# Node activations computed in the last stage, edge activations kept on chip, VectorE operands in PSUM: a two-layer graph network on one core

## The chip, the cores and the metric

The kernel runs on one core of one Trainium2 chip. A core has TensorE (matrix products and transposes, output in PSUM), VectorE, ScalarE, GpSimd and SyncE, which work in parallel and meet at semaphores. Bulk data go through DMA queues that SyncE, ScalarE and GpSimd feed. The metric is the device time of one execution in microseconds, from the first to the last instruction with what lies around them.

## The reference

`x` is 50,000 nodes by 128 features in float32; there are 25,000 edges, sorted by their target. Cut to what matters:

```python
h = relu(layernorm(x))
# layer 0
msg = relu(concat(h[src], h[dst], w) @ W1 + b1) @ W2 + b2
agg = segment_max(msg, dst)                     # 0 where a node has no edge
x1  = x + relu(concat(h, agg) @ U1 + c1) @ U2 + c2
# layer 1
h   = relu(layernorm(x1))
# self loops: deg = 1 + number of incoming edges
agg = segment_sum(h[src'] @ W * dinv[src'] * dinv[dst'], dst') + bias
a   = where(agg >= 0, agg, 0.01 * agg)
y   = (a - mean(a, nodes)) * rsqrt(var(a, nodes) + 1e-5) * gamma + beta
out = x1 + y
```

## The kernel before

Nodes go in 98 tiles of 512 (128 partitions, four rows of 128 features each), edges in 49 blocks of 512. Each step `i` of each stage handles edge block `i` and node tiles `2i` and `2i+1`; `d` numbers the two tiles, `k = i % 4` the ring buffer. `steps` writes the first steps out, runs a loop of four steps a turn, and writes the last 13 out. Every engine has its own program per stage; its order within a step is fixed by hand in that engine's `step`, and `back(n, ...)` means the block n steps earlier. Between two stages all engines meet.

**Stage A** (to about 905 us) gathers rows of `x`, computes layer 0 and writes four tables to DRAM: `x1_d` and `h_d` by node (`h` is relu of the layer norm of x1), `xe_d` and `he_d` by edge block, for the targets. Targets' `h` is scattered into `h_d` too; nodes with edges are overwritten with their edge results.

**Stage B** (913 to 1241 us). GpSimd gathers `h_d` rows of the sources (L1102). ScalarE takes their absolute value (L1217). TensorE transposes and subtracts the targets' rows (L1270, L1271) into PSUM, VectorE scans along the edges (L1132), multiplies by the share 1/degree (L1140), and TensorE multiplies by `W` (L1252). Node tiles are loaded, transposed (L1260), passed through ScalarE (L1226) and multiplied by `W` (L1283). ScalarE copies both kinds of products with the bias to SBUF (`ms` L1203, `hn` L1234), and VectorE's `leaky` forms max(0.01 v, v) from that one tile (L1143) and then its statistics (L1148). For the first 36 blocks the results, 256 KB each, are stored to `act_d` (two a step) and `acte_d` from ScalarE's queue (L1213, L1207); the results of the last 13 blocks stay in SBUF (`kept_tile`).

**Stage C** (1242 us to the end). From the statistics VectorE and ScalarE form `scale` and `shift` per feature (L1369 to L1388). Then for each block: SyncE loads activations (`oa`, L1348; not for the last 13 blocks) and rows of x1 (`ox`, L1351), ScalarE applies scale and shift (L1424), TensorE transposes back (L1440), VectorE adds x1 (L1401, two node tiles into `oo`, the edge tile into `hn`), ScalarE's queue stores the node tiles to the output (L1416), and GpSimd, once these stores have landed, scatters the edge tile over it (L1329, four DMAs of 128 rows each, behind a copy of their indices, L1319). The output rows of nodes with edges come from the scatter. VectorE's edge sum waits until the scatter of four blocks earlier has landed (`o_put`).

`hold` is GpSimd's and VectorE's wait together with a count of it:

```python
        def hold(eng, signal, value):
            if not isinstance(value, int) or value > 0:
                eng.wait_ge(signal, value)
                eng.sem_inc(s_held, 1)
```

## Time and profile before

| | us |
|---|---|
| median of three runs (lowest, highest) | 1584.18 (1577.07, 1584.21) |
| profiled execution: its time, its span | 1587.09, 1585.5 |
| VectorE busy in the span | 958.2 |
| ScalarE busy | 943.0 |
| GpSimd busy | 1027.9 |
| TensorE busy | 1135.8 |

The profile is of one execution. Busy time leaves out waits and the issue of DMAs. A duration printed for one instruction overlaps the next one's start a little on VectorE, ScalarE and TensorE, so a sequence is read from start to start. The idle time in square brackets stands before the instruction, with what ended it.

### The profile page before, as it was taken

Reading aid. Unit: us, or ns where it says so; the run is one execution under the profiler, and the core shown is the slowest. Engines: PE = TensorE matmul, PEld = TensorE weight load, DVE = VectorE, ACT = ScalarE, POOL = GpSimd, SP = SyncE. Lnnn points to the kernel's source line nnn. Section 1 sums busy time; section 2 is a strip of 40 time slices with the busy share of each in tenths; the row PEclk is TensorE's granted clock in tenths of the full one; section 3 lists DMA queues with packets and bytes.
Section 4 is the critical chain, followed back from the end, with each engine's and each line's share of the span. In section 5 each row is a group of like instructions: output and inputs, shape, how many; then the busy total and the mean of one; then the engine's idle time right before and its main releaser. Section 6 shows DMA issues by size and latency. Waiting matters only on the chain. (4 is left out here: it accounts for less than half of the span.)

```text
span 1585.5 us, 25153 instructions
## 1 busy us (share of the span) xinstructions
PE 1135.8 (72%) x4920; PEld 718.8 (45%) x4920; DVE 958.2 (60%) x2375; ACT 943.0 (59%) x1963; POOL 1027.9 (65%) x1041
## 2 busy tenths in 40 slices
PE   1398888888888888888888368888898555444440
PEld 0255445454554545544544245555566333333330
DVE  3486676676676676676675347888898632232320
ACT  0487777787777777777777435555555444333330
POOL 2657677677677767767763476777886166666665
PEclk9999989989989989989989779999999755555555
...
GB/s 70 110 171 158 183 188 160 178 201 161 180 199 167 177 201 170 172 205 172 173 193 122 141 282 332 366 369 377 366 347 226 243 403 405 369 349 306 234 215 41
DMA packets 202023, 359.93 MB, mean 227 GB/s; under 512 B 36188, under 2 KB 40479, under 8 KB 201977
## 3 DMA queue, kind: packets, MB, share of 16 engines
...
HBM read 209.56 MB, written 157.51 MB: 232 GB/s over the span
## 5 line engine op out<-in xcount | busy, mean ns | idle before, releaser
L302 POOL DMA_INDIRECT xg<-in_x,get_idx x392 | 397.4, 1014 | 155.0 <-issue 110.7
L684 POOL DMA_INDIRECT h_d<-he,put_idx x196 | 194.3, 991 | 155.0 <-DMA h_d<-h1n 105.8
L1102 POOL DMA_INDIRECT xg<-h_d,get_idx x196 | 233.7, 1192 | 84.6 <-issue 73.4
L1329 POOL DMA_INDIRECT out_x<-hn,put_idx x196 | 190.8, 974 | 133.2 <-issue 96.9
L922 ACT ACTIVATE hn<-xn,nb,rs 128x128 f32<-128x128 f32 x392 | 160.5, 485 | 0.0
L893 ACT ACTIVATE h1n<-x1n,nb,rs 128x128 f32<-128x128 f32 x392 | 155.5, 481 | 1.7 <-DVE nb L768 1.7
L1401 DVE TENSOR_TENSOR hn<-bank,xg 128x512 f32<-128x512 f32 x49 | 33.9, 691 | 190.0 <-DMA out_x<-hn,put_idx 186.4
L1044 PE MATMUL bank<-ident,xg 128*128 128x128 f32 x196 | 50.7, 408 | 129.4 <-ACT hg L922 117.7
L1270 PE MATMUL bank<-ident,xg 128*128 128x128 f32 x392 | 82.6, 294 | 75.7 <-ACT xg L1217 75.7
L1032 PE MATMUL bank<-tn,u1a 128*128 128x512 f32 x196 | 127.0, 782 | 0.0
L1234 ACT ACTIVATE hn<-bank,biasc 128x512 f32<-128x512 f32 x98 | 67.3, 687 | 87.4 <-PE bank L1283 87.4
L997 PE MATMUL bank<-u,zn 128*128 128x128 f32 x784 | 113.5, 288 | 0.0
L1440 PE MATMUL bank<-ident,ze 128*128 128x128 f32 x196 | 53.1, 425 | 82.1 <-DVE hn L1401 71.2
L796 DVE TENSOR_TENSOR x1n<-bank,xn 128x512 f32<-128x512 f32 x98 | 67.8, 692 | 70.5 <-PE bank L997 41.1
L997 PEld LDWEIGHTS bank<-u,zn 128*128 128x128 f32 x784 | 94.8, 191 | 22.2 <-issue 22.2
L1440 PE MATMUL bank<-ident,hs 128*128 128x128 f32 x196 | 53.7, 428 | 69.9 <-ACT hs L1424 69.8
L1270 PEld LDWEIGHTS bank<-ident,xg 128*128 128x128 f32 x392 | 61.7, 198 | 85.2 <-ACT xg L1217 71.7
L1044 PEld LDWEIGHTS bank<-ident,xg 128*128 128x128 f32 x196 | 32.6, 203 | 138.7 <-issue 135.5
L1283 PE MATMUL bank<-tn,wg 128*128 128x512 f32 x196 | 94.0, 603 | 0.2 <-ACT tn L1226 0.2
L1424 ACT ACTIVATE hs<-hd,shift,scale 128x512 f32<-128x512 f32 x36 | 29.2, 812 | 102.2 <-PE bank L1440 49.8
L788 DVE TENSOR_TENSOR xe<-bank,xg 128x512 f32<-128x512 f32 x49 | 33.9, 692 | 84.6 <-PE bank L997 84.6
L922 ACT ACTIVATE hg<-xg,nb,rs 128x128 f32<-128x128 f32 x196 | 80.1, 481 | 0.6 <-DVE nb L837 0.6
...
## 6 DMA issues: line engine op xcount, KB each, us to landing
xn<-in_x SPq DMA_DIRECT2D x98, 256.0 KB, 4.1
x_d<-x1n SPq DMA_DIRECT2D x98, 256.0 KB
h_d<-h1n ACTq DMA_DIRECT2D x98, 256.0 KB, 2.4
h1n<-h_d SPq DMA_DIRECT2D x98, 256.0 KB, 5.8
out_x<-zn ACTq DMA_DIRECT2D x98, 256.0 KB, 6.3
act_d<-zn ACTq DMA_DIRECT2D x72, 256.0 KB, 5.0
keepb<-pen_d SPq DMA_DIRECT2D x49, 256.0 KB, 5.5
xe_d<-xe SPq DMA_DIRECT2D x49, 256.0 KB, 4.4
```

Of the source, the lines that this page charges most:

```text
L302: g.indirect_dma_start(out=xg[k][:, j * D:(j + 1) * D], out_offset=None, in_=x[:, :], in_offset=bass.IndirectOffsetOnAxis(ap=get_idx[k][:, ...
L684: g.indirect_dma_start(out=h_d[:, :], in_=he[k][:, j * D:(j + 1) * D], out_offset=bass.IndirectOffsetOnAxis(ap=put_idx[k][:, j:j + 1], axi ...
L893: last = s.activation(h1n[k4][:, row], x1n[k4][:, row], ACT.Relu, bias=nb1[k2][:, m:m + 1], scale=rs1[k2][:, J + m:J + m + 1])
L922: last = s.activation(to[:, j * D:(j + 1) * D], of[:, j * D:(j + 1) * D], ACT.Identity, bias=nb0[k % 2][:, m:m + 1], scale=rs0[k % 2][:, J ...
L997: last = mm(to[:, j * D:(j + 1) * D], of[:, j * P:(j + 1) * P], u2[:, :], start=False, stop=j == J - 1)
L1032: mm((BN, BM)[d][:, :], u1a[:, :], tn[d][:, :], start=True, stop=True).then_inc(a_npre, 1)
L1044: last = tr(BT[n][:, j * P:(j + 1) * P], tile[:, j * D:(j + 1) * D], ident[:, :])
L1102: g.indirect_dma_start(out=xg[k][:, j * D:(j + 1) * D], out_offset=None, in_=h_d[:, :], in_offset=bass.IndirectOffsetOnAxis(ap=get_idx[k][ ...
L1270: mm(to, xg[k][:, row], ident[:, :], start=True, stop=False)
L1283: mm(BN[d][:, :], wg[:, :], tn[d][:, :], start=True, stop=True).then_inc(b_nw, 1)
L1329: g.indirect_dma_start(out=out[:, :], in_=hn[k][:, j * D:(j + 1) * D], out_offset=bass.IndirectOffsetOnAxis(ap=put_idx[k][:, j:j + 1], axi ...
L1440: last = tr(bank[(3 * k + n) % 6][:, j * D:(j + 1) * D], oy[n][k % 2][:, j * P:(j + 1) * P], ident[:, :])
```

## The change

Stage B no longer writes node activations anywhere: they are computed there for the statistics alone, and `act_d` is gone. Edge activations of all 49 blocks stay in SBUF (`acte`), so nothing is stored in stage B. To make room, the buffers that only stage A uses are released. Stage A saves scale and bias of each node row's layer norm in `ln_t`.

In stage B the product of the edge block with `W` comes before the multiplication by the share, which VectorE now does from PSUM to PSUM (`BE`, the eighth bank). ScalarE writes 0.01 v + 0.01 bias to SBUF, and VectorE's `leaky` forms max(v + bias, that) with v read from PSUM. The orders within a step of TensorE (the edge product ahead of the node products) and VectorE (the edge activation ahead of the node activations) change, and so do the waits.

In stage C node activations are computed anew from the rows of x1 that are loaded there anyway: VectorE applies the saved scale and bias to the rows (`node_rows`), TensorE transposes them (`forward`), ScalarE takes relu (`hidden`), TensorE multiplies by `W` (`times_w`), ScalarE and VectorE form the leaky activation (`biased`, `leaky`), ScalarE scale and shift (`outputs`), TensorE transposes back (`backward`), VectorE adds x1 (`add_rows`). The node stores move from ScalarE's to SyncE's queue, which issues store and load by turns, and GpSimd waits for both node stores of a step at once.

The diff, cut to its core:

```diff
         def edge_relu(i, k, h):
+            wait(dve, a_nb1, i + 1)
+            v.tensor_copy(ln_t[:, cols(i, 4 * J)], rs1[k % 2][:, J:5 * J]).then_inc(a_ln, 1)
             wait(dve, a_hq, i + 1)
             v.tensor_scalar(he[k][:, :], he[k][:, :], 0.0, None, ALU.min).then_inc(a_he, 1)
...
-spare = xn + xe + x1n
-kept = spare + [sb(f"kept{n}", [P, G]) for n in range(3 * KEPT - len(spare))]
-def kept_tile(i, n):
-    return kept[3 * (i - (EG - KEPT)) + n] if isinstance(i, int) and EG - KEPT <= i < EG else None
+acte_loop = sb("acte", [P, LOOP_END * G])
+acte_rest = [sb(f"acte{n}", [P, G]) for n in range(EG - LOOP_END)]
+def acte(i):
+    if not isinstance(i, int):
+        return acte_loop[:, bass.ds(i * G, G)]
+    return acte_loop[:, i * G:(i + 1) * G] if i < LOOP_END else acte_rest[i - LOOP_END][:, :]
...
         def scan_step(i, k, h):
             wait(dve, b_tr, i + 1)
             wait(dve, b_mask[k], 32 * h + 32)
+            wait(dve, b_w, i - 1)
             wait(dve, b_scan, i)
             v.tensor_tensor_scan(
                 scan[k % 2][:, :], keepb[k][:, :], BS[k % 2][:, :],
...
         def degree_step(i, k, h):
-            wait(dve, b_scan, i + 1)
-            wait(dve, b_w, i - 1)
-            v.tensor_tensor(ze[k % 2][:, :], scan[k % 2][:, :], hd[k][:, :], ALU.mult).then_inc(b_wd, 1)
-        def leaky(to, of):
-            return v.scalar_tensor_tensor(out=to[:, :], in0=of[:, :], scalar=SLOPE, in1=of[:, :],
-                                          op0=ALU.mult, op1=ALU.max)
+            wait(dve, b_w, i + 1)
+            wait(dve, b_act, i)
+            v.tensor_tensor(BE[:, :], BW[:, :], hd[k][:, :], ALU.mult).then_inc(b_wd, 1)
+        def leaky(to, of, of_slope):
+            return v.scalar_tensor_tensor(out=to, in0=of[:, :], scalar=biasc[:, :], in1=of_slope[:, :],
+                                          op0=ALU.add, op1=ALU.max)
...
         def node_activation(i, k, h):
...
                 wait(dve, b_nb, 2 * i + d + 1)
-                if not kept_tile(i, d):
-                    wait(dve, b_an[2 * k2 + d], 16 * fill2(k, h))
-                leaky(nodes[d], hn[2 * k2 + d]).then_inc(b_nact, 1)
...
+                leaky(zn[2 * (k % 2) + d][:, :], BN[d], hn[2 * (k % 2) + d]).then_inc(b_nact, 1)
+        def edge_activation(i, k, h):
             wait(dve, b_we, i + 1)
-            if not kept_tile(i, 2):
-                wait(dve, b_ae[k2], 16 * fill2(k, h))
-            leaky(edges, ms[k2]).then_inc(b_act, 1)
+            leaky(acte(i), BE, ms[k % 2]).then_inc(b_act, 1)
...
         def step(i, k, h):
             if there(back(1, i, k, h)[0]):
                 scan_step(*back(1, i, k, h))
             if there(back(2, i, k, h)[0]):
+                edge_activation(*back(2, i, k, h))
                 node_activation(*back(2, i, k, h))
             if there(back(1, i, k, h)[0]):
                 degree_step(*back(1, i, k, h))
             if there(back(2, i, k, h)[0]):
-                activation(*back(2, i, k, h))
+                all_statistics(*back(2, i, k, h))
             if there(back(-3, i, k, h)[0]):
                 place_sources(*back(-3, i, k, h))
...
         def edge_bias(i, k, h):
-            wait(act, b_w, i + 1)
+            wait(act, b_wd, i + 1)
             wait(act, b_act, i - 1)
-            s.activation(ms[k % 2][:, :], BW[:, :], ACT.Identity, bias=biasc[:, :]).then_inc(b_we, 1)
-        def store_edges(i, k, h):
-            wait(act, b_act, i + 1)
-            act.dma_start(block_rows(acte_d, i), zr[k % 2][:, :]).then_inc(b_ae[k % 2], 16)
-        def store_nodes(i, k, h):
-            for d in range(2):
-                k4 = 2 * (k % 2) + d
-                wait(act, b_nact, 2 * i + d + 1)
-                act.dma_start(block_rows(act_d, 2 * i + d), zn[k4][:, :]).then_inc(b_an[k4], 16)
+            s.activation(ms[k % 2][:, :], BE[:, :], ACT.Identity, bias=biasc_slope[:, :],
+                         scale=SLOPE).then_inc(b_we, 1)
...
                     s.activation(hn[2 * (b[1] % 2) + d][:, :], BN[d][:, :], ACT.Identity,
-                                 bias=biasc[:, :]).then_inc(b_nb, 1)
-            if there(back(2, i, k, h)[0]) and not kept_tile(back(2, i, k, h)[0], 0):
-                store_nodes(*back(2, i, k, h))
-                store_edges(*back(2, i, k, h))
...
+                                 bias=biasc_slope[:, :], scale=SLOPE).then_inc(b_nb, 1)
...
         def times_w(i, k, h):
-            wait(pe, b_wd, i + 1)
-            wait(pe, b_we, i)
-            mm(BW[:, :], wg[:, :], ze[k % 2][:, :], start=True, stop=True).then_inc(b_w, 1)
+            wait(pe, b_scan, i + 1)
+            wait(pe, b_wd, i)
+            mm(BW[:, :], wg[:, :], scan[k % 2][:, :], start=True, stop=True).then_inc(b_w, 1)
...
             if there(i):
                 edge_rows(i, k, h)
             if there(back(1, i, k, h)[0]):
+                times_w(*back(1, i, k, h))
                 for d in range(2):
                     wait(pe, b_nrelu, 2 * (i - 1) + d + 1)
-                    wait(pe, b_nb, 2 * (i - 1) + d - 1)
+                    wait(pe, b_nact, 2 * (i - 1) + d - 1)
                     mm(BN[d][:, :], wg[:, :], tn[d][:, :], start=True, stop=True).then_inc(b_nw, 1)
-                times_w(*back(1, i, k, h))
-        steps(pe, EG, step, 4, KEPT)
+        steps(pe, EG, step, 4, EG - LOOP_END)
         step(EG, EG % 4, EG // 4)
...
+BT, BM, BY = bank[0:2], bank[2:4], bank[4:8]
+ox = [xg[n // 2][:, (n % 2) * G:(n % 2 + 1) * G] for n in range(8)]
+oxe = he
+hr = h1n
+ua = ms
+oy = [scan, keepb[0:2], ze]
...
-            for d in range(2):
-                hold(g, o_st[2 * (k % 2) + d], 16 * fill2(k, h) + 16)
+            hold(g, o_st[k % 2], 32 * fill2(k, h) + 32)
             for j in range(J):
                 g.indirect_dma_start(
...
     def _(sp):
+        def store(i, k, h, d):
+            wait(sp, o_sum, 3 * i + d + 1)
+            if isinstance(i, int) and 2 * i + d == NG - 1:
+                sp.wait_ge(o_st[k % 2], 32 * fill2(k, h) + 16)
+            sp.dma_start(rows(out, 2 * i + d, D), oo[2 * (k % 2) + d][:, :]).then_inc(o_st[k % 2], 16)
         def step(i, k, h):
-            for n in range(3):
-                if not kept_tile(i, n):
-                    wait(sp, o_y, 3 * (i - 4) + n + 1)
-                    a = block_rows(act_d, 2 * i + n) if n < 2 else block_rows(acte_d, i)
-                    sp.dma_start(oa[n][k][:, :], a).then_inc(o_ld[n][k], 16)
-                wait(sp, o_sum, 3 * (i - 4) + n + 1)
-                r = rows(x1_d, 2 * i + n, D) if n < 2 else block_rows(xe_d, i)
-                sp.dma_start(ox[n][k][:, :], r).then_inc(o_ld[n][k], 16)
-        steps(sp, EG, step, 4, KEPT)
+            for d in range(2):
+                if there(back(4, i, k, h)[0]):
+                    store(*back(4, i, k, h), d)
+                sp.dma_start(ox[2 * k + d], rows(x1_d, 2 * i + d, D)).then_inc(o_x[k], 16)
+            wait(sp, o_sum, 3 * (i - 4) + 3)
+            sp.dma_start(oxe[k][:, :], block_rows(xe_d, i)).then_inc(o_xe[k], 16)
...
         chained(v.tensor_tensor(c["prod"], c["mean"], c["scale"], ALU.mult))
         v.tensor_tensor(c["shift"], betac[:, :], c["prod"], ALU.subtract).then_inc(o_coef, 1)
...
+        def node_rows(i, k, h):
+            k2 = k % 2
+            v.tensor_copy(ln[k2][:, :], ln_t[:, cols(i, 4 * J)]).then_inc(o_ln, 1)
+            wait(dve, o_x[k], 32 * h + 32)
+            wait(dve, o_ln, i + 1)
+            for d in range(2):
+                wait(dve, o_t, 2 * (i - 2) + d + 1)
+                for j in range(J):
+                    row, m = slice(j * D, (j + 1) * D), J * d + j
+                    last = v.tensor_scalar(hr[2 * k2 + d][:, row], ox[2 * k + d][:, row], ln[k2][:, m:m + 1],
+                                           ln[k2][:, 2 * J + m:2 * J + m + 1], ALU.mult, ALU.add)
+                last.then_inc(o_r, 1)
+        def leaky(i, k, h):
+            for d in range(2):
+                wait(dve, o_u, 2 * i + d + 1)
+                v.scalar_tensor_tensor(out=ua[d][:, :], in0=BM[d][:, :], scalar=biasc[:, :], in1=ua[d][:, :],
+                                       op0=ALU.add, op1=ALU.max).then_inc(o_a, 1)
+        def add_rows(i, k, h, part):
+            k2 = k % 2
+            for n in part:
                 wait(dve, o_tr, 3 * i + n + 1)
-                wait(dve, o_ld[n][k], loaded(i, h))
                 if n < 2:
-                    k4 = 2 * (k % 2) + n
-                    wait(dve, o_st[k4], 16 * fill2(k, h))
-                    to = oo[k4]
+                    wait(dve, o_st[k2], 32 * fill2(k, h))
+                    to, of = oo[2 * k2 + n], ox[2 * k + n]
                 else:
                     wait(dve, o_put[k], 64 * h)
-                    to = hn[k]
-                v.tensor_tensor(to[:, :], bank[(3 * k + n) % 6][:, :], ox[n][k][:, :], ALU.add).then_inc(o_sum, 1)
-        steps(dve, EG, step, 4, KEPT)
+                    wait(dve, o_xe[k], 16 * h + 16)
...
+                v.tensor_tensor(to[:, :], BY[(3 * k + n) % 4][:, :], of, ALU.add).then_inc(o_sum, 1)
+        def step(i, k, h):
+            if there(back(1, i, k, h)[0]):
+                leaky(*back(1, i, k, h))
+            if there(back(2, i, k, h)[0]):
+                add_rows(*back(2, i, k, h), (0, 1))
+            if there(back(-1, i, k, h)[0]):
+                node_rows(*back(-1, i, k, h))
+            if there(back(2, i, k, h)[0]):
+                add_rows(*back(2, i, k, h), (2,))
...
         s.activation(small["std"][:, :], small["var"][:, :], ACT.Sqrt, bias=eps_col[:, :]).then_inc(o_std, 1)
         act.wait_ge(o_coef, 1)
+        def hidden(i, k, h):
+            for d in range(2):
+                wait(act, o_t, 2 * i + d + 1)
+                wait(act, o_w, 2 * (i - 1) + d + 1)
+                s.activation(tn[d][:, :], BT[d][:, :], ACT.Relu).then_inc(o_h, 1)
+        def biased(i, k, h):
+            for d in range(2):
+                wait(act, o_w, 2 * i + d + 1)
+                wait(act, o_y, 2 * (i - 1) + d + 1)
+                s.activation(ua[d][:, :], BM[d][:, :], ACT.Identity, bias=biasc_slope[:, :],
+                             scale=SLOPE).then_inc(o_u, 1)
+        def affine(to, of):
+            return s.activation(to[:, :], of, ACT.Identity, bias=small["shift"][:, :],
+                                scale=small["scale"][:, :])
+        def outputs(i, k, h):
+            wait(act, o_tr, 3 * (i - 2) + 3)
+            affine(oy[2][k % 2], acte(i)).then_inc(o_ye, 1)
+            for d in range(2):
+                wait(act, o_a, 2 * i + d + 1)
+                affine(oy[d][k % 2], ua[d][:, :]).then_inc(o_y, 1)
+        def step(i, k, h):
+            if there(back(1, i, k, h)[0]):
+                biased(*back(1, i, k, h))
+            if there(i):
+                hidden(i, k, h)
+            if there(back(1, i, k, h)[0]):
+                outputs(*back(1, i, k, h))
+        steps(act, EG, step, 4, EG - LOOP_END)
+        step(EG, EG % 4, EG // 4)
+    @block.tensor
+    def _(pe):
+        def forward(i, k, d):
+            wait(pe, o_r, 2 * i + d + 1)
+            wait(pe, o_h, 2 * (i - 1) + d + 1)
+            for j in range(J):
+                last = tr(BT[d][:, j * P:(j + 1) * P], hr[2 * (k % 2) + d][:, j * D:(j + 1) * D], ident[:, :])
+            last.then_inc(o_t, 1)
+        def times_w(i, d):
+            wait(pe, o_h, 2 * i + d + 1)
+            wait(pe, o_a, 2 * (i - 1) + d + 1)
+            mm(BM[d][:, :], wg[:, :], tn[d][:, :], start=True, stop=True).then_inc(o_w, 1)
+        def backward(i, k, h, n):
+            if n < 2:
+                wait(pe, o_y, 2 * i + n + 1)
+            else:
+                wait(pe, o_ye, i + 1)
+            wait(pe, o_sum, 3 * i + n - 3)
+            for j in range(J):
+                last = tr(BY[(3 * k + n) % 4][:, j * D:(j + 1) * D],
+                          oy[n][k % 2][:, j * P:(j + 1) * P], ident[:, :])
+            last.then_inc(o_tr, 1)
         def step(i, k, h):
             for n in range(3):
+                if there(back(2, i, k, h)[0]):
+                    backward(*back(2, i, k, h), n)
+                if there(i) and n < 2:
+                    forward(i, k, n)
+            if there(i):
+                for d in range(2):
+                    times_w(i, d)
+        steps(pe, EG, step, 4, EG - LOOP_END)
+        for i in range(EG, EG + 2):
+            step(i, i % 4, i // 4)
 _INPUTS = ["x", "src", "dst", "edge_weight", "L0_gnn_W1", "L0_gnn_b1", "L0_gnn_W2", "L0_gnn_b2", "L0_gnn_U1",
```

## Rows read from the trace of the kernel before

**Rows 1.** Table of stages: stretch, its length, each engine's busy time, clock, DMA share, GB/s

```profile
935.00:1160.00 225.00, 194.35 (x1043) 133.71 (x1042) 191.47 (x312) 122.94 (x208) 166.62 (x141) 0.98 1.02 361
1160.00:1235.00 75.00, 67.21 (x368) 47.49 (x366) 66.86 (x108) 43.88 (x75) 50.74 (x41) 0.98 0.74 250
1262.00:1460.00 198.00, 99.67 (x389) 72.33 (x390) 60.59 (x95) 74.72 (x98) 125.40 (x153) 0.53 1.01 372
1460.00:1540.00 80.00, 39.38 (x156) 29.69 (x156) 24.04 (x39) 28.95 (x39) 50.68 (x64) 0.50 0.70 232
```

**Rows 2.** Costliest groups: busy us and mean ns, then idle time before them

```profile
L1401 DVE TENSOR_TENSOR hn<-bank,xg 128x512 f32<-128x512 f32 x49 | 33.9, 691 | 190.0 <-DMA out_x<-hn,put_idx 186.4
```

**Rows 3.** GpSimd in order of time in stage C: start, length

```profile
1538.17 0.21 POOL L1319 COPY put_idx<-put_t 128x4 int32<-128x4 int32 x1
1539.70 0.98 POOL L1329 DMA_INDIRECT out_x<-hn,put_idx  x1 [1.32 <-issue]
1540.98 0.97 POOL L1329 DMA_INDIRECT out_x<-hn,put_idx  x1 [0.30 <-issue]
...
1544.49 0.21 POOL L1319 COPY put_idx<-put_t 128x4 int32<-128x4 int32 x1
```

**Rows 4.** All scatters of stage C: least, median, greatest ns, first and last start

```profile
L1329 POOL DMA_INDIRECT out_x<-hn,put_idx x196: 965/972/1025, 1261.7 to 1575.2; - x196
```

**Rows 5.** ScalarE's 49 abs of stage B, and idle us and times before them

```profile
L1217 ACT ACTIVATE xg<-xg x49: 620/630/637, 923.9 to 1227.8; 128x512 f32<-128x512 f32 x49
...
  DMA xg<-h_d,get_idx: 44.7, 11
```

**Rows 6.** Order of time in a step of stage B with stores

```profile
1065.61 0.63 ACT L1217 ACTIVATE xg<-xg 128x512 f32<-128x512 f32 x1 [0.91 <-issue]
...
1067.10 0.69 ACT L1203 ACTIVATE ms<-bank,biasc 128x512 f32<-128x512 f32 x1
...
1068.18 1.88 PE L1283 MATMUL bank<-tn,wg 128*128 128x512 f32 x4
...
1070.18 0.69 ACT L1234 ACTIVATE hn<-bank,biasc 128x512 f32<-128x512 f32 x1 [0.17 <-PE bank L1283]
...
1071.37 0.35 ACTq L1207 DMA_DIRECT2D acte_d<-zr  x1
1071.76 0.63 ACT L1217 ACTIVATE xg<-xg 128x512 f32<-128x512 f32 x1 [0.90 <-issue]
```

**Rows 7.** Order of time in a step of stage B without stores

```profile
1222.58 0.62 ACT L1217 ACTIVATE xg<-xg 128x512 f32<-128x512 f32 x1
...
1223.33 1.26 DVE L1143 SCALAR_TENSOR_TENSOR kept<-hn 128x512 f32<-128x512 f32 x2
...
1225.32 1.88 PE L1283 MATMUL bank<-tn,wg 128*128 128x512 f32 x4
...
1227.23 0.69 ACT L1234 ACTIVATE hn<-bank,biasc 128x512 f32<-128x512 f32 x1 [0.17 <-PE bank L1283]
...
1227.82 0.62 ACT L1217 ACTIVATE xg<-xg 128x512 f32<-128x512 f32 x1
```

**Rows 8.** Costliest groups: the scatters of stage A, the gathers of stage B

```profile
L684 POOL DMA_INDIRECT h_d<-he,put_idx x196 | 194.3, 991 | 155.0 <-DMA h_d<-h1n 105.8
L1102 POOL DMA_INDIRECT xg<-h_d,get_idx x196 | 233.7, 1192 | 84.6 <-issue 73.4
```

**Rows 9.** VectorE's product of two SBUF tiles in stage B: ns

```profile
L1140 DVE TENSOR_TENSOR ze<-scan,hd x49: 680/686/693, 929.7 to 1235.2; 128x512 f32<-128x512 f32 x49
```

**Rows 10.** Order of time where the coefficients are ready in stage C

```profile
1249.51 0.81 ACT L1424 ACTIVATE hs<-hd,shift,scale 128x512 f32<-128x512 f32 x1 [0.89 <-DVE shift L1388]
...
1250.37 1.11 PE L1440 MATMUL bank<-ident,hs 128*128 128x128 f32 x4 [13.12 <-ACT hs L1424]
```

**Rows 11.** VectorE in order of time in stage A: the row affine of the edge block

```profile
507.98 1.13 DVE L776 TENSOR_SCALAR he<-xe,st,rse 128x128 f32<-128x128 f32 x4
```

**Rows 12.** DMA issues of 1462 to 1540 us: count, size, median us to landing

```profile
he<-x_d SPq DMA_DIRECT2D x10, 256.0 KB, 5.1
```

126 lines of the change are left out of this document (45 added, 81 removed).

## Prediction, made before the changed kernel was seen

> **What bounds the kernel now.** I read the table of stages first, then the waits of each stage, then the order of time inside one step of stages B and C. The profiled execution took 1587.1 us (span 1585.5); the sum below is made against it. The median of the runs is 1584.2, so 2.9 us are taken off at the end.
>
> The table of stages [rows 1] invites one reading: the DMA engines are busy 1.02 of the time in stage B's stored steps and 1.01 in stage C's, at 361 and 372 GB/s, so the two stages look bound by transfers, and the change removes 36 x 3 tiles of 256 KB twice, once written and once read. The same table shows the stretches that have no such tiles: 250 and 232 GB/s at shares 0.74 and 0.70. If transfers were the bound, the steps there would be far shorter. They are not.
>
> *Stage C.* VectorE idled 186.4 us for the scatter that frees its buffer for the edge sum [rows 2], and GpSimd's step without activation loads is 6.32 us [rows 3]: a small copy, four scatters of 0.97 with 0.30 between them, and the waits and the branch ahead of the first. Over the whole stage, first to last scatter 313.4 us for 48.75 steps [rows 4], it is 6.43. So all of stage C runs at GpSimd's own pace, with or without saturated DMA engines: the saturation costs at most 0.1 us a step.
>
> *Stage B.* From the first to the last use of gathered rows 303.9 us pass for 48 steps, 6.33 each [rows 5]. A stored step goes round like this [rows 6]: ScalarE's abs at 1065.61; TensorE's 16 edge products and then, 2.57 later, the first node product; the second node bias 2.00 after that; then three DMA issues on ScalarE's queue until 1071.72; the next abs at 1071.76. That is 6.15. Where nothing is stored the same round has only the bias between product and abs [rows 7]: 2.74, 1.91 and 0.59, together 5.24. These short steps did not shorten the stage much, because the gathers came late (44.7 us of waits [rows 5]): GpSimd needs 4 x (1.19 + 0.30) = 5.96 us a step at the gathers' mean price [rows 3, 8].
>
> **The change, part by part.**
>
> *Stage A* gets one copy of 16 elements a step, between two VectorE instructions of which the second waits for the first's result. I cost it at 0; lying bare at 0.1 us it would be 5 us. The set-up gains one instruction, 0.2 us.
>
> *Stage B, what goes.* The three DMA issues leave ScalarE's queue: 6.15 − 5.24 = 0.9 us of the round. The gathers lose the VectorE instructions with two SBUF operands; at the price of the scatters of stage A [rows 8] GpSimd's step would fall from 5.96 to 4 x (0.99 + 0.30) = 5.2 us.
>
> *Stage B, what comes.* First, the order on TensorE: the edge product with wg (0.86 us: two products take 1.88 with their overlap [rows 7]) now stands ahead of the two node products. It enters the round abs, edge rows, node products, bias: 2.57 + 0.86 + 2.00 + 0.60 = 6.03, or 5.85 with the shorter distances of rows 7.
> Second, a new round. A node product now waits until VectorE itself has read the node bank (b_nact in place of b_nb); VectorE does that only behind the edge activation; and that waits for ScalarE's edge bias of the same step. From abs to the end of the edge bias it is 2.18 [rows 6]; edge activation and first node activation are 0.60 + 0.69 and a hand-over, 1.33 [rows 7]; then both node products to the bias 2.00, and 0.60 to the next abs: 6.1. With hand-overs I take 6.15. Two rounds of nearly equal length bind where the one with the DMA issues did, and the 0.9 us removed is given back.
> VectorE keeps its nine large instructions; it is busy 191.5 of 225 us [rows 1], 5.4 us a step, and stays below 6.15. An operand in PSUM costs 691 ns [rows 2] against 686 with both in SBUF [rows 9], so 0. An output that VectorE writes to PSUM stands in no row: bounded by 0 and by a second 0.69, which would bring the round to 6.8; I take 0, as the operand is the nearest row.
> The Trainium skill, "VectorE: DVE Perf Modes", section on the TRN2 errata, gives a PSUM source a fixed cost of 120 cycles against 58, an estimate of 65 ns more an instruction. By it the second round would gain two of these, 0.13 us a step and 6 us in all; the rows show 5 ns instead.
>
> Loop steps: 8 turns of four at 4 x 6.15 + 0.2 for the branch, and 16 steps at 6.15: 296.8 against 303.9, **−7 us**. Each 0.1 us of error in the round is 5 us.
>
> *Start of stage C.* Before, the coefficients stood at 1249.5 [rows 10] and the first scatter went at 1261.7 [rows 4]. Now there come behind the coefficients: VectorE's row affine (four tensor_scalar in 1.13 us [rows 11], eight a step), transposes at the low clock (1.11 a group [rows 10]), relu 0.7, two products (3.5, twice the time of rows 7), bias 0.7, leaky 0.7, the next step's relu, three affines (0.8 each [rows 10]), transposes back, the sums with another row affine among them, and the landing of the node stores (5.1, as for a load [rows 12]). Laid out in each engine's order, step 0's edge sum ends near 1266.5 and its first scatter goes near 1268: **+6 us**. Bounds 0 and +12.
>
> *Stage C, per step.* GpSimd drops one of its two store waits. Ahead of the first scatter lie 1.32 us for four waits and a branch [rows 3]; I take 0.1 off, bounds 0 and 0.2. VectorE's eight tensor_scalar a step now share time with the scatters. In stage A, where such instructions also run, a scatter takes 991 ns [rows 8] against 972 here [rows 4]; they are at least twice as dense now, so +0.03 a scatter, +0.12 a step; bounds 0 and what the gathers have more, +0.2 each or 0.8 a step. Together 0: 49 steps keep 6.43, less a little as the loads lighten: **−1**.
> What covers this: VectorE's step is 5 x 0.60 + 8 x 0.28 + 0.1 = 5.3 us [rows 7, 11]; ScalarE's seven instructions at 0.69 to 0.81 at most 5.3 [rows 6, 10]; TensorE's 20 transposes at 0.14 and two products 1.88, 4.7 at the high clock and about twice that at the low one [rows 7, 10]. The load of x1 may start when the sum four steps back is done and is used one step later: three issues of 0.35 [rows 6] and a landing of 5.1 [rows 12], 6.1 us, just under 6.43. If the cover went, each 0.1 us a step would be 5 us.
>
> **Sum:** −7 + 6 − 1 = −2 on 1587.1, so 1585, and 1582 against the median.
>
> **Rivals.**
>
> *The shorter round is kept (faster).* If the rounds of stage B are looser than I make them, TensorE's 5.24 or VectorE's 5.4 becomes the floor and the stage falls by 48 x 0.7 = 33 us, to 1549. For it: steps of 5.24 exist [rows 7]. Against: it needs the edge product out of the round, and it is written ahead of the node products.
> A second way to the same side: the gathers are what binds stage B, and the port comes free; 196 x 0.2 us = 39 us, 1545. Against it: in the stored steps ScalarE waits for nothing of GpSimd's [rows 6]. The Trainium skill, "SBUF — State Buffer", section "Who interferes with whom", says that a VectorE instruction with two SBUF inputs holds up a GpSimd instruction that reads SBUF; the gathers' 1192 ns agrees. I give the two 0.13.
>
> *Stage C leaves GpSimd's pace (slower).* One mechanism: VectorE's row affine waits for x1 rows whose load was freed one step before. It decides from 6.4 us on between a sum and the landing of the load that it frees; at 7.0 it costs 49 x 0.57 = 28 us, 1610. TensorE at its low clock would act alike (9 us a step, 120 us), but a stretch with TensorE busy 86% was granted 0.98, and 0.53 went with 50% [rows 1], so a TensorE that becomes the bound should get its clock back. 0.20 for both.
>
> *Stage B's new round is longer than its parts (slower).* At 6.5 a step, from hand-overs or a dear output to PSUM, it costs 17 us over my sum: 1599. 0.12.
>
> *The forecast*, 0.55, has its own range 1572 to 1594.
>
> **How the numbers follow.** A measurement of this kernel tells 0.5%, 8 us, from no change: 1576 and 1592. Of the forecast 0.12 falls below, 0.36 within, 0.07 above. The faster rivals add 0.13 below. Of stage C's rival 0.02 lies within and 0.18 above; of stage B's 0.04 and 0.08. Faster 0.25, same 0.42, slower 0.33. The range leaves out about 0.1 at each end: 1560 to 1608.
>
> **What the profile after would show.** Right: 6.0 to 6.3 us from abs to abs in stage B, the edge activation waiting for the edge bias in every step, gathers near 1.0 us and GpSimd idle for about 0.9 a step; stage C at 6.3 to 6.5 from copy to copy with VectorE waiting for the scatter; the first scatter 17 to 20 us after the coefficients; DMA shares near 0.7 in both stages. Wrong: steps of 5.3 to 5.6 in stage B; a row affine that waits for a load in each step of stage C; TensorE at the low clock there through the stage.

## The result, and the profile after

The changed kernel takes 1598.9 us (median of four runs, 1596.9 to 1599.9) against 1583.1 for the kernel before on the same chip: ratio 1.0106, 95% interval 1.0078 to 1.0134, slower by 1.1%. The forecast was 1582 and 42% for no change. The profiled executions differ less, 1595.0 against 1585.5 us of span: the one of before was slower than its four timed runs, the one of the changed kernel was the fastest of its own. The places below add up to these 9.5 us; no trace shows where the other 6 of the 15.8 us between the medians lie.

The table of stages of the changed kernel, columns as in [rows 1]:

```profile
935.00:1160.00 225.00, 198.07 (x1037) 127.58 (x1037) 196.22 (x310) 118.02 (x206) 137.60 (x139) 1.00 0.78 242
1160.00:1235.00 75.00, 68.00 (x359) 43.86 (x358) 67.22 (x105) 41.32 (x72) 41.07 (x42) 1.00 0.72 226
1265.00:1460.00 195.00, 151.21 (x809) 97.14 (x808) 180.64 (x469) 152.10 (x237) 119.57 (x145) 1.00 0.78 241
```

The DMA engines are no longer full, the gathers cost 996 ns instead of 1192, and TensorE has its high clock in stage C too. None of this shortened the kernel. The instructions that mark the stages (ScalarE's abs, the statistics' end, the scatters), as in [rows 4, 5]:

```profile
L1202 ACT ACTIVATE xg<-xg x49: 618/620/632, 923.7 to 1231.5; 128x512 f32<-128x512 f32 x49
L1358 DVE BATCH_NORM_AGGREGATE moments<-stats x1: 4136/4136/4136, 1250.0 to 1250.0; 128x2 f32<-128x882 f32 x1
L1307 POOL DMA_INDIRECT out_x<-hn,put_idx x196: 964/971/1101, 1274.9 to 1584.6; - x196
```

Against before: stage B from first to last abs 307.8 instead of 303.9, **+3.9**. From the last abs to the statistics' end 18.5 instead of 14.1 (1227.8 to 1241.9), **+4.4**. From there to the first scatter 24.9 instead of 19.8, **+5.1**. First to last scatter 309.7 instead of 313.5, **−3.8**. Stage A is the same within 0.2.

One step of stage B's loop, in order of time, which answers to [rows 6]:

```profile
1044.37 0.62 ACT L1202 ACTIVATE xg<-xg 128x512 f32<-128x512 f32 x1
...
1045.84 0.70 ACT L1197 ACTIVATE ms<-bank,biasc_slope 128x512 f32<-128x512 f32 x1
...
1046.69 0.75 DVE L1145 SCALAR_TENSOR_TENSOR acte<-bank,biasc,ms 128x512 f32 x1 [0.83 <-ACT ms L1197]
...
1047.36 1.40 DVE L1145 SCALAR_TENSOR_TENSOR zn<-bank,biasc,hn 128x512 f32<-128x512 f32 x2
1048.25 1.96 PE L1262 MATMUL bank<-tn,wg 128*128 128x512 f32 x4 [0.29 <-DVE zn L1145]
...
1050.32 0.69 ACT L1219 ACTIVATE hn<-bank,biasc_slope 128x512 f32<-128x512 f32 x1 [0.17 <-PE bank L1262]
...
1050.90 0.62 ACT L1202 ACTIVATE xg<-xg 128x512 f32<-128x512 f32 x1
```

This is the second round of the prediction, link for link: abs, edge bias, edge activation (VectorE idles 0.83 us for ScalarE), node activation, node product (TensorE idles 0.29 us for VectorE), node bias, abs. It takes 6.53 us in each loop step and 6.34 in each of the written-out ones; the prediction had 6.15. In a written-out step the hand-over from ScalarE's edge bias to VectorE's edge activation is 0.03 us instead of 0.15 (1232.97 + 0.70 to 1233.70):

```profile
1232.97 0.70 ACT L1197 ACTIVATE ms<-bank,biasc_slope 128x512 f32<-128x512 f32 x1
1233.70 0.75 DVE L1145 SCALAR_TENSOR_TENSOR acte<-bank,biasc,ms 128x512 f32<-128x512 f32 x1 [0.71 <-ACT ms L1197]
```

The loop as such is not the reason. In the kernel before, the same hand-over takes 0.03 us in all 36 steps that write to the buffer `zr`, in the loop too; in kernel 8 (below), whose bias and activation are those of the kernel before, it takes 0.14 or 0.15 in the 21 steps of the loop in which VectorE waits for it, and 0.03 outside. One step of each:

```profile
1003.31 0.69 ACT L1203 ACTIVATE ms<-bank,biasc 128x512 f32<-128x512 f32 x1
1004.03 0.69 DVE L1143 SCALAR_TENSOR_TENSOR zr<-ms 128x512 f32<-128x512 f32 x1 [1.10 <-ACT ms L1203]
...
1033.11 0.69 ACT L1200 ACTIVATE ms<-bank,biasc 128x512 f32<-128x512 f32 x1
1033.96 0.69 DVE L1144 SCALAR_TENSOR_TENSOR acte<-ms 128x512 f32 x1 [2.31 <-ACT ms L1200]
```

What differs in this instruction is its output: a fixed buffer before, and after the change a place in `acte` that is computed from the loop's counter. That this costs the 0.12 us fits all three kernels; no experiment changed it alone.

In stage B's tail the same round runs with nothing to overlap it. The last edge product waits 1.30 us for the scan, TensorE loses its high clock (four node products in 3.38 us instead of 1.96; granted clock 1.00 over 1235 to 1240 us, 0.66 over 1240 to 1245), and the last activations follow one by one:

```profile
1239.39 1.12 PE L1230 MATMUL bank<-scan,wg 128*128 128x512 f32 x2 [1.30 <-DVE scan L1134]
...
1241.08 3.38 PE L1262 MATMUL bank<-tn,wg 128*128 128x512 f32 x4 [0.57 <-DVE zn L1145]
...
1245.80 0.75 DVE L1145 SCALAR_TENSOR_TENSOR acte<-bank,biasc,ms 128x512 f32<-128x512 f32 x1 [1.82 <-ACT ms L1197]
```

### The profile page after: what moved, and what is told of

It reads as the page before. It is cut to its first block and busy times, and to the rows that moved or that the text cites. A ratio compares the mean times of both kernels' runs of the same rounds, so it can differ in the third digit from the quotient of the medians.

```text
span 1595.0 us, 27002 instructions
## 1 busy us (share of the span) xinstructions
PE 1223.0 (77%) x5508; PEld 747.1 (47%) x5508; DVE 1141.8 (72%) x2964; ACT 1047.5 (66%) x2159; POOL 990.6 (62%) x1041
## 5 line engine op out<-in xcount | busy, mean ns | idle before, releaser
L1103 POOL DMA_INDIRECT xg<-h_d,get_idx x196 | 195.2, 996 | 125.7 <-issue 84.0
L1219 ACT ACTIVATE hn<-bank,biasc_slope 128x512 f32<-128x512 f32 x98 | 67.4, 688 | 149.6 <-PE bank L1262 149.6
L894 ACT ACTIVATE h1n<-x1n,rs 128x128 f32<-128x128 f32 x392 | 155.5, 481 | 1.7 <-DVE rs L767 1.7
L1478 PE MATMUL bank<-tn,wg 128*128 128x512 f32 x196 | 99.6, 632 | 33.1 <-DVE ms L1396 28.4
L1389 DVE TENSOR_SCALAR h1n<-xg,ln 128x128 f32<-128x128 f32 x392 | 106.4, 358 | 5.2 <-DMA xg<-x_d 2.5
L1262 PE MATMUL bank<-tn,wg 128*128 128x512 f32 x196 | 97.1, 618 | 11.2 <-DVE zn L1145 10.2
L1472 PE MATMUL bank<-ident,h1n 128*128 128x128 f32 x392 | 64.7, 289 | 47.6 <-DVE h1n L1389 47.1
L1436 ACT ACTIVATE tn<-bank 128x512 f32<-128x512 f32 x98 | 58.3, 598 | 60.2 <-PE bank L1472 58.9
L835 DVE RECIPROCAL rs<-sd 128x16 f32<-128x16 f32 x49 | 12.4, 252 | 107.0 <-ACT sd L917 106.9
```

Of the source, the lines that this page charges most:

```text
L894: last = s.activation(h1n[k4][:, row], x1n[k4][:, row], ACT.Relu, bias=rs1[k2][:, 3 * J + m:3 * J + m + 1], scale=rs1[k2][:, J + m:J + m + 1])
L1103: g.indirect_dma_start(out=xg[k][:, j * D:(j + 1) * D], out_offset=None, in_=h_d[:, :], in_offset=bass.IndirectOffsetOnAxis(ap=get_idx[k][ ...
L1262: mm(BN[d][:, :], wg[:, :], tn[d][:, :], start=True, stop=True).then_inc(b_nw, 1)
L1389: last = v.tensor_scalar(hr[2 * k2 + d][:, row], ox[2 * k + d][:, row], ln[k2][:, m:m + 1], ln[k2][:, 2 * J + m:2 * J + m + 1], ALU.mult, ...
L1478: mm(BM[d][:, :], wg[:, :], tn[d][:, :], start=True, stop=True).then_inc(o_w, 1)
```

## The experiments

All but number 4 (one run only) were timed in three rounds, each beside the kernel before on the same chip. Stage B is first to last abs in the profile, a step is a 48th of it, gathers are the mean of one within 935 to 1160 us.

| kernel | ratio to before (95%) | stage B, us | a step | gather, ns |
|---|---|---|---|---|
| before | 1 | 303.9 | 6.33 | 1190 |
| changed | 1.0106 (1.0078 to 1.0134) | 307.8 | 6.41 | 996 |
| 1 nodes first | 0.9965 (0.9951 to 0.9979) | 287.9 | 6.00 | 996 |
| 2 product last | 1.0176 (1.0150 to 1.0202) | 316.3 | 6.59 | 997 |
| 3 both | 0.9846 (0.9819 to 0.9873) | 270.8 | 5.64 | 998 |
| 5 thin tiles (of before) | 0.9986 (0.9971 to 1.0000) | 298.3 | 6.21 | 1220 |
| 6 stores on SyncE's queue (of before) | 1.0723 (1.0678 to 1.0769) | 413.9 | 8.62 | 1037 |
| 7 the same, early (of before) | 1.0013 (1.0000 to 1.0026) | 306.2 | 6.38 | 1294 |
| 8 stage B as before | 1.0060 (1.0043 to 1.0077) | 302.6 | 6.30 | 1304 |
| 9 both, activations from SBUF | 0.9853 (0.9816 to 0.9890) | 271.0 | 5.65 | 1082 |
| 10 both, degree from SBUF | 0.9845 (0.9821 to 0.9868) | 272.2 | 5.67 | 1075 |
| 11 as 8, degree from PSUM | 0.9786 (0.9770 to 0.9802) | 261.1 | 5.44 | 1005 |
| 12 three scatters | 0.9808 (0.9774 to 0.9842) | 309.3 | 6.44 | 996 |
| 13 branch outside | 0.9793 (0.9769 to 0.9817) | 270.4 | 5.63 | 996 |

### Which round sets the step: 1, 2, 3

**1.** In the changed kernel, on VectorE:

```diff
-                        edge_activation(*back(2, i, k, h))
                         node_activation(*back(2, i, k, h))
+                        edge_activation(*back(2, i, k, h))
```

> The changed kernel, with one swap in stage B: VectorE does the two node activations ahead of the edge activation. Theory: stage B's step is set by the round abs, edge bias, edge activation, first node activation, node product, node bias; with the swap a node product no longer waits for ScalarE's edge bias, and stands where TensorE's own order puts it, 2.57 + 0.86 = 3.43 us after the abs instead of 3.88. So 6.53 in the loop's steps becomes 6.1, 6.34 in the written-out ones 6.0, stage B 307.8 becomes about 290, and the kernel about 1580. Rival (the round through the edge product was already the longer, or VectorE with its dearer instructions is): no change, 6.5 a step and 1598. Rival (the gathers bind): no change either, and GpSimd would show no idle time.

Measured: 1576.4 us, stage B 20 us shorter. The node product stands 3.42 us after the abs, right behind the edge product, and the round abs, edge rows, edge product, node products, bias takes 6.00:

```profile
1052.23 0.62 ACT L1202 ACTIVATE xg<-xg 128x512 f32<-128x512 f32 x1
...
1054.79 1.02 PE L1230 MATMUL bank<-scan,wg 128*128 128x512 f32 x2
...
1055.65 1.88 PE L1262 MATMUL bank<-tn,wg 128*128 128x512 f32 x4
...
1057.65 0.69 ACT L1219 ACTIVATE hn<-bank,biasc_slope 128x512 f32<-128x512 f32 x1 [0.17 <-PE bank L1262]
```

So the round through the edge activation is what bound the changed kernel, and the prediction's first round (6.03) is the next. This swap of two calls alone makes the change a small gain.

**2.** On TensorE (and VectorE's `degree_step` behind `all_statistics`):

```diff
-                        times_w(*back(1, i, k, h))
                         for d in range(2):
...
                             mm(BN[d][:, :], wg[:, :], tn[d][:, :], start=True, stop=True).then_inc(b_nw, 1)
+                        times_w(*back(1, i, k, h))
```

> The changed kernel, with the node products ahead of the edge product on TensorE (as in the kernel before), and the degree product moved behind the statistics on VectorE so that it does not hold them up; VectorE still does the edge activation ahead of the node activations. Theory: the round through the edge activation stays as it is, so the step stays at 6.3 to 6.5 us and the kernel at 1590 to 1600. Rival (the edge product put in front of the node products is what lengthened the step): 0.86 us a step less, 5.7, and the kernel near 1560.

Measured: 1609.8 us, 6.73 a step in the loop. No gain, as the theory had it, and above its upper end of 1600: TensorE, freed of the edge product, now idles 1.26 us a step for VectorE's node activation, and the edge bias starts 1.68 us after the abs instead of 1.47.

**3.** Both edits.

> Both edits together: node activations ahead of the edge activation, node products ahead of the edge product, degree product behind the statistics. Theory: neither round is left; what remains is 2.57 + 2.00 + 0.60 = 5.2 us of the short round, GpSimd's 5.2 and VectorE's nine large instructions, 0.7 + 3 x 0.75 + 0.69 + 3 x 0.68 and a copy, 5.8 with its hand-overs. VectorE becomes the bound: 5.7 to 5.9 a step, stage B 307.8 becomes about 280, the kernel about 1571, which is less than the kernel before. Rival (one round of about 6 us is left over that the theory does not name): 1583 as with the first edit alone.

Measured: 1556.7 us, better than expected: 1.5% less than before, 2.6% less than the changed kernel. VectorE is the bound. It was busy 222.9 of 225 us, and its instructions follow each other without a gap, 5.59 us from scan to scan:

```profile
1044.34 1.27 DVE L1134 TENSOR_TENSOR_SCAN scan<-keepb,scan,bank 128x512 f32<-128x512 f32 x1
1045.53 1.38 DVE L1145 SCALAR_TENSOR_TENSOR zn<-bank,biasc,hn 128x512 f32<-128x512 f32 x2
1046.83 0.74 DVE L1145 SCALAR_TENSOR_TENSOR acte<-bank,biasc,ms 128x512 f32 x1
1047.49 1.27 DVE L1150 BATCH_NORM_STATS2 stats<-zn 128x512 f32 x2
1048.68 0.67 DVE L1150 BATCH_NORM_STATS2 stats<-acte  x1
1049.27 0.68 DVE L1142 TENSOR_TENSOR bank<-bank,hd 128x512 f32<-128x512 f32 x1
...
1049.93 1.27 DVE L1134 TENSOR_TENSOR_SCAN scan<-keepb,scan,bank 128x512 f32<-128x512 f32 x1
```

### What a PSUM operand costs: 4

```diff
-                    leaky(acte(i), BE, ms[k % 2]).then_inc(b_act, 1)
+                    v.scalar_tensor_tensor(out=acte(i), in0=BE[:, :], scalar=0.0, in1=ms[k % 2][:, :],
+                                           op0=ALU.add, op1=ALU.max).then_inc(b_act, 1)
...
+                    v.scalar_tensor_tensor(out=zn[2 * (k % 2)][:, :], in0=of[:, :], scalar=biasc[:, :],
+                                           in1=of[:, :], op0=ALU.add, op1=ALU.max).then_inc(b_nact, 1)
```

> The changed kernel, with three forms of the same VectorE instruction in stage B's step. The edge activation reads PSUM and takes an immediate 0.0 for its scalar instead of the bias column (it leaves out the bias in that operand); the first node activation reads its two operands from SBUF and takes the bias column (it leaves out the operand without the slope); the second is as it was, PSUM and the column, 750 ns. Theory A (the PSUM operand costs the 60 ns): edge 750, first node 690. Theory B (the column costs them): edge 690, first node 750. Theory C (each costs a part): both about 720. If the first is right, a scan or product with a PSUM operand must be told apart, as those took 690 with one and 686 with none.

Measured: groups of stage B, busy us and mean ns:

```profile
L1145 DVE SCALAR_TENSOR_TENSOR zn<-bank,biasc,hn 128x512 f32<-128x512 f32 x44 | 32.8, 745 | 0.0
L1156 DVE SCALAR_TENSOR_TENSOR zn<-hn,biasc 128x512 f32<-128x512 f32 x44 | 32.7, 742 | 0.0
...
L1164 DVE SCALAR_TENSOR_TENSOR acte<-bank,ms 128x512 f32 (+1 forms) x44 | 30.4, 691 | 36.3 <-ACT ms L1201 36.3
```

PSUM with the immediate 691, SBUF with the column 742, PSUM with the column 745: the bias column in place of the immediate costs 50 to 55 ns, the PSUM operand 3 ns or less. The step fell from 6.53 to 6.48. Theory B holds.

The Trainium skill, "VectorE: DVE Perf Modes", section on the TRN2 errata, gives 120 cycles of fixed cost for a PSUM source against 58, an estimated 65 ns more. These rows do not show it: the operand's place made 3 ns or less.

### What bound stage B before: 5, 6, 7, 8

**5.** In the kernel before, this store, the one of the edges and the loads alike:

```diff
-                        act.dma_start(block_rows(act_d, 2 * i + d), zn[k4][:, :]).then_inc(b_an[k4], 16)
+                        act.dma_start(block_rows(act_d, 2 * i + d)[:, 0:D], zn[k4][:, 0:D]).then_inc(b_an[k4], 16)
```

> The kernel before, with the stored activation tiles cut to a quarter in width, at the store in stage B and at the load in stage C; the number of DMA issues and all waits stay (three quarters of each stored tile are not kept, so the output of those columns is not the reference's). Theory: the saturated DMA engines (shares of 1.02 and 1.01) bound nothing; stage B stays at 304 us within 3, stage C at 311 to 313 from first to last scatter, the kernel within 3 us of before. Rival (the two stages were bound by transfers, and the change ought to have gained from that): both fall to the pace of the unstored steps or of GpSimd's fast gathers, 10 to 30 us less.

Measured: 1581.5 us; stage B 5.6 us shorter (3 were allowed), first to last scatter 313.4. DMA shares fell from 1.02 to 0.88 and from 1.01 to 0.81. Full DMA engines cost at most these 5.6 us in stage B, 0.12 a step, and nothing in stage C.

**6.** Stage B's three stores from SyncE's queue, behind the loads of step i, for the tiles of step i − 5:

```diff
+                    if there(back(5, i, k, h)[0]) and not kept_tile(back(5, i, k, h)[0], 0):
+                        store_nodes(*back(5, i, k, h))
+                        store_edges(*back(5, i, k, h))
```

> The kernel before, with stage B's three stores a step issued from SyncE's queue instead of ScalarE's; same bytes. Theory: the 0.9 us of issues leave ScalarE's round abs, edge rows, node products, bias, issues, and 5.24 us are left of it; then the gathers bind, at 4 x (1.19 + 0.30) = 5.96 a step. Stage B 303.9 becomes about 288, the kernel 13 to 17 us less, about 1567. Rival (transfers bound the stage): no change. Rival (another round of 6.1 us is there in the kernel before too): 0 to 3 us less.

Measured: 1698 us, wrong by 130, and no answer to the question. The stores stood behind loads that wait for TensorE's transposes, and VectorE's node activation waited 88.4 us of 935 to 1160 us for their landing.

**7.** The same ahead of the loads, for step i − 4.

> The kernel before with stage B's stores from SyncE's queue once more, put ahead of the loads of step i for the tiles of step i - 4, so that no load that is waited for late stands before them. In the earlier try the store of step m stood behind the loads of step m + 5, and VectorE waited 3.8 us a step for its landing. Theory: with that wait gone ScalarE's round is 5.24 and the gathers at 1.19 bind: 5.8 to 6.1 a step, stage B 303.9 becomes 280 to 293, the kernel 10 to 24 us less. Rival (the transfers bind after all, or the queue's three issues of 0.35 us delay the loads): no change or more time.

Measured: 1583.5 us, no gain; the rival's figure, though not its reasons. ScalarE now waited 35.9 us within 935 to 1160 us for gathered rows (4.8 in the kernel before), and a gather cost 1294 ns.

**8.** The changed kernel with stage B computed as before, nothing stored (among others):

```diff
-                    v.tensor_tensor(BE[:, :], BW[:, :], hd[k][:, :], ALU.mult).then_inc(b_wd, 1)
+                    v.tensor_tensor(ze[k % 2][:, :], scan[k % 2][:, :], hd[k][:, :], ALU.mult).then_inc(b_wd, 1)
...
-                            wait(pe, b_nact, 2 * (i - 1) + d - 1)
+                            wait(pe, b_nb, 2 * (i - 1) + d - 1)
```

> The changed kernel with stage B computed as before the change (degree product ahead of the product with wg, both operands of the three activations from SBUF, banks given back by ScalarE, node products ahead of the edge product), but with nothing stored: edge activations go into the kept tile, node activations are dropped. It undoes the part that takes operands from PSUM, and keeps the new last stage. Theory: no round through the activations, 5.24 of ScalarE's round are left; the gathers are slower than now (1.1 to 1.2 us), so GpSimd sets the step at 5.7 to 6.0: stage B 274 to 288 and the kernel 1564 to 1578, less than both. Rival (what VectorE took from PSUM was needed for the step): 6.1 or more a step, 1590.

Measured: 1591.0 us; stage B 302.6, 15 above the range. With no store at all stage B takes what it took before. Steps of 5.2 us stand between steps of 6 to 8.4. GpSimd and VectorE in order of time:

```profile
1037.12 0.99 POOL L1103 DMA_INDIRECT xg<-h_d,get_idx  x1 [0.30 <-issue]
1037.60 1.27 DVE L1144 SCALAR_TENSOR_TENSOR zn<-hn 128x512 f32<-128x512 f32 x2
1038.42 2.52 POOL L1103 DMA_INDIRECT xg<-h_d,get_idx  x1 [0.30 <-issue]
1038.79 0.69 DVE L1141 TENSOR_TENSOR ze<-scan,hd 128x512 f32<-128x512 f32 x1
1039.39 0.69 DVE L1144 SCALAR_TENSOR_TENSOR acte<-ms 128x512 f32 x1
...
1041.25 0.99 POOL L1103 DMA_INDIRECT xg<-h_d,get_idx  x1 [0.30 <-issue]
```

The gather that begins while VectorE is in a row of instructions with two SBUF operands takes 2.52 us: it ends 0.86 after the last of the row (1039.39 + 0.69 = 1040.08, 1040.94). One that begins elsewhere takes 0.99. So it is throughout: of the 141 gathers of 935 to 1160 us, 53 begin inside such an instruction or row and take 1.82 us on average, the other 88 take 0.996 and none of them over 1.1. Of the 53, 49 end 0.86 us or more behind the row's end; 4 get in between two of its instructions. The changed kernel has no such instruction in stage B, and none of its 139 gathers there took over 1.1.

In the kernel before the same arithmetic holds for single instructions (a gather at 1002.29 within the degree product 1002.25 to 1002.93 ended at 1003.80). There 66 of 141 gathers begin inside, more than here, but they take 1.41: its rows hold three such instructions at most, those of kernels 7 and 8 reach four in 13 and 14 steps of this stretch.

The Trainium skill, "SBUF — State Buffer", section "Who interferes with whom", calls the ports that VectorE and GpSimd share an exclusive lock: a VectorE instruction with two SBUF inputs holds up a GpSimd instruction that reads SBUF. The trace agrees (1.82 against 0.996).

### Which operand: 9, 10, 11

**9.** Kernel 3 with the three activations as before, both operands from SBUF and the immediate slope:

```diff
-                    return v.scalar_tensor_tensor(out=to, in0=of[:, :], scalar=biasc[:, :], in1=of_slope[:, :],
-                                                  op0=ALU.add, op1=ALU.max)
+                    return v.scalar_tensor_tensor(out=to, in0=of_slope[:, :], scalar=SLOPE, in1=of_slope[:, :],
+                                                  op0=ALU.mult, op1=ALU.max)
```

> The kernel with both order edits (node activations first, node products first), and in it the three activations of stage B's step made as before the change: both operands from SBUF and the immediate slope for the scalar. It is the counterpart of the change's VectorE part alone. Theory: each of the three instructions takes 0.69 instead of 0.74 (VectorE's step 5.59 becomes 5.43), but the gathers, which ran at 0.996, go towards the 1.192 they took before, 4 x (1.19 + 0.30) = 5.96 a step: stage B 270.8 becomes about 285, the kernel about 1571. Rival (the gathers' price came from the stores' traffic and not from VectorE's operands): gathers stay at 1.00, the step is 5.43, stage B 262 and the kernel near 1549.

Measured: 1559.0 us, between the two. The instructions fell to 0.68 and gave VectorE about 0.16 us a step; the gathers rose by 0.08 each, 0.34 a step, so that GpSimd, at 4 x (1.08 + 0.30) = 5.53, now sets most steps.

**10 and 11.** Kernel 3 with the degree product's operand from SBUF, and kernel 8 with it from PSUM:

```diff
-                    v.tensor_tensor(BE[:, :], BW[:, :], hd[k][:, :], ALU.mult).then_inc(b_wd, 1)
+                    v.tensor_tensor(BE[:, :], scan[k % 2][:, :], hd[k][:, :], ALU.mult).then_inc(b_wd, 1)
```

```diff
-                    v.tensor_tensor(ze[k % 2][:, :], scan[k % 2][:, :], hd[k][:, :], ALU.mult).then_inc(b_wd, 1)
+                    v.tensor_tensor(ze[k % 2][:, :], BS[k % 2][:, :], hd[k][:, :], ALU.mult).then_inc(b_wd, 1)
```

> The kernel with both order edits, and one operand of one instruction changed: the degree product of stage B takes the scanned tile in SBUF for its first operand instead of the product with wg in PSUM (so the product with wg is left out of the edges' values; it is still computed and waited for). Theory: it is this TENSOR_TENSOR with two SBUF operands that holds the gathers up. In the kernel with stage B as before, a gather that runs while it does takes 1.9 us and more, others 1.0. One gather a step gets 0.9 dearer, GpSimd's step becomes 4 x 1.30 + 0.9 = 6.1 and more, stage B 270.8 becomes 290 to 300, the kernel 1577 to 1587. Rival (all two-operand instructions act alike, the three activations' 0.08 a gather with them): gathers at 1.03, stage B unchanged.

> The changed kernel with stage B as before and nothing stored (gathers 1.30, stage B 302.6), and the opposite edit: the degree product takes the edge rows in PSUM for its first operand instead of the scanned tile in SBUF (so the running sum is left out of the edges' values), and TensorE waits for that instruction before it writes the bank again. Theory: the gathers fall to 1.08, as in the kernel with both order edits and activations from SBUF; GpSimd's step falls to 5.5, and of stage B 302.6 are left 262 to 275, the kernel 1551 to 1565. Rival (stage B's step there is set by the ScalarE round or by VectorE and not by GpSimd): less than 5 us gained, 1586 or more.

Measured, 10: stage B +1.4 only, far below the 290 to 300 of the theory. A gather that begins inside the degree product takes 1.41 (1037.17, the product 1037.03 to 1037.72), not 1.9: no other such instruction stands beside it. GpSimd's 4 x 1.30 + 0.41 = 5.6 still fits VectorE's 5.59.

Measured, 11: stage B 302.6 becomes 261.1 and the kernel 1549.3, both a little beyond the theory, and the fastest here (it leaves out the running sum, so it cannot be used as it is). One operand of one instruction is worth 41 us: it breaks the row, and the 54 of 164 gathers that still begin beside a two-operand instruction take 1.03 on average. A gather that begins beside the degree product now finds the way free:

```profile
1005.84 0.99 POOL L1103 DMA_INDIRECT xg<-h_d,get_idx  x1 [0.52 <-issue]
1005.90 1.27 DVE L1144 SCALAR_TENSOR_TENSOR zn<-hn 128x512 f32<-128x512 f32 x2
1007.09 0.69 DVE L1141 TENSOR_TENSOR ze<-bank,hd 128x512 f32<-128x512 f32 x1
1007.14 0.99 POOL L1103 DMA_INDIRECT xg<-h_d,get_idx  x1 [0.30 <-issue]
```

### Stage C: 12, 13

**12.** The changed kernel with `range(J - 1)` in place of `range(J)` for the scatters, and 48 in place of 64 in their waits.

> The changed kernel, with three of the four scatters of each step of stage C (a quarter of the edge rows is not written). Theory: GpSimd's own step still sets stage C, 6.35 us. With three scatters it needs 5.1, and VectorE comes next: busy 180.6 of 195 us, 5.9 a step. First to last scatter 309.7 becomes 285 to 292, and the kernel about 20 us less, 1579. Rival (VectorE, which waits only 5.6 us for the scatters in the whole stage, or a round through all engines has become the bound): 6.3 a step as before, no change.

Measured: 1553.1 us, ratio 0.9808 (0.9774 to 0.9842); first to last scatter 263.9 instead of 309.7, 5.4 a step. GpSimd sets stage C, as predicted, and the next bound is lower than expected: VectorE was busy 189.75 of 195 us at 5.4 a step. The expected 5.9 divided VectorE's busy time by GpSimd's steps; but in the changed kernel VectorE begins the stage ahead of the scatters, at 5.4 a step, until its four buffers are full, and did 32 edge sums in the stretch that held 29 groups of scatters.

**13.** Kernel 3 with the branch around the loop, and the copy of the indices behind the scatters of the step before:

```diff
-                    with g.If(late > 0):
+                    if keep:
                         g.dma_start(block_rows(acte_d, i), hn[k][:, :]).then_inc(o_keep, 16)
...
+                with g.If(late > 0):
+                    all_scatters(True)
+                with g.If(late < 1):
+                    all_scatters(False)
```

> The kernel with both order edits of stage B; in stage C GpSimd's branch on late edges stands once around the loop instead of in each step (the loop is written twice), and the copy of a step's four indices is made right behind the scatters of the step before. Nothing on the other engines changes. Theory: GpSimd's own step sets stage C, 6.32 us, of which 1.5 lie between the last scatter of a step and the first of the next; without the branch and the wait for the copy about 0.9 are left: 5.7 a step, 48.75 x 0.6 = 29 us less, and the kernel near 1528. VectorE at 5.4 is the next bound. Rival (the time between the scatters is the wait for sums and stores, not the branch): less than 5 us gained, 1552 or more.

Measured: 1550.6 us, 2.1% less than before and the fastest version that computes everything; but first to last scatter went from 310.3 to 302.1, 0.17 a step, not 0.6. Between two steps' scatters 1.37 us are left on average (1.54 in kernel 3), the copy among them. In 36 of these 49 places the profile names no wait (issue), in 9 a sum of VectorE's and in 4 the landing of a node store, nearly as in kernel 3 (37, 8 and 4); so neither the theory nor the rival is shown, and what fills this time stays open:

```profile
1320.63 0.97 POOL L1309 DMA_INDIRECT out_x<-hn,put_idx  x1 [0.30 <-issue]
1321.58 0.22 POOL L1298 COPY put_idx<-put_t 128x4 int32 x1
1323.02 0.98 POOL L1309 DMA_INDIRECT out_x<-hn,put_idx  x1 [1.22 <-issue]
```

## Why the prediction was wrong

**Stage B's second round (−7 forecast, +3.9 measured): wrong by its size.** The mechanism was the right one, and experiment 1 shows that it binds. The term that failed is "edge activation and first node activation are 0.60 + 0.69 and a hand-over, 1.33", with "With hand-overs I take 6.15" behind it. From the edge bias' end (1046.54) to the node product (1048.25) it is 1.71: two hand-overs of 0.15 where 0.04 had been counted, and 0.67 + 0.74 for two activations with the bias column, 0.12 more. The products to the bias took 2.07 for 2.00. That is 6.53 for 6.1. Of the hand-overs 0.12 us comes with the edge activation's new output (above), which the prediction put at nothing. "Each 0.1 us of error in the round is 5 us" was right.

The rival with a round of 6.5 and 1599 us, at 0.12, had what happened in stage B; that its 1599 meets the measured 1598.9 is in part luck. It put 17 us over the sum on the round, where the trace has 10.9; the tail's 4.4 stood in neither, and the traces place 9.5 us in all.

The first round's "5.85 with the shorter distances of rows 7" is a wrong sum: they give 2.57 + 0.86 + 1.91 + 0.59 = 5.93, which is what the written-out steps of experiment 1 take. The forecast did not rest on it.

**What bound stage B before: half of it.** The round with the issues was there, but "The three DMA issues leave ScalarE's queue: 0.9 us of the round" counted on GpSimd's 5.96, at 1.19 a gather, for what is left without them. But the gathers' price is not fixed. With the issues moved (7) or gone (8) the gathers grew to 1.30 and stage B stayed at 303 to 306. The 0.9 us was not to be had without an operand from PSUM; with one it is (11: 261.1). The rival "the gathers are what binds stage B, and the port comes free", held unlikely because ScalarE did not wait for GpSimd in stored steps, has a worth of 39 us, near the 41 of experiment 11, though from other terms (its gathers fall from 1.30 to 1.00, not from 1.19); the second round then took it all.

The prediction also read 44.7 us of waits as gathers that came late in the short steps. Of these, 27.5 stand ahead of stage B's first abs, and 8.7 from 1160 us on:

```profile
923.92 0.63 ACT L1217 ACTIVATE xg<-xg 128x512 f32<-128x512 f32 x1 [27.46 <-DMA xg<-h_d,get_idx]
```

**The price of PSUM: right.** 0 for the operand (4), 0 for the output (the degree product into PSUM took 690 ns, for 686 in [rows 9]). Not seen was the third thing that changed in that instruction, the column.

**Stage B's tail (0 by silence, +4.4): missed.** A round that overlaps with nothing costs its full length. Kernels 1 and 3, where the round is shorter, have 15.7 and 15.9 for 18.5. The low clock stands in it with 1.35 us, from the first node product to the second node bias (3.42 for 2.07).

**Start of stage C (+6, measured +5.1): right in its sum;** of its terms, the two products took 2.51 us for the 3.5 counted.

**Stage C (−1, measured −3.8): right mechanism,** GpSimd's own pace, shown by 12. The time between two steps' scatters fell from 1.61 to 1.53 us, close to the 0.1 taken off for the dropped store wait. Scatters took 975 ns for 974 before, so the 0.12 us a step for VectorE's tensor_scalar was not there. The rivals for stage C (waits for x1, TensorE's low clock) did not occur: the row affine waited 5.0 us in all, the clock was 1.00.

Left open: why most gathers in the rows of kernel 8 cannot get in between two instructions (4 of 53), while in kernel 9 30 of 67 do; whether the computed output address alone makes the 0.12 us of the hand-over; and what fills GpSimd's time between two steps' scatters.
